# GpSimd's dispatch scatters wait for TensorE signals, and expert rows are turned two tiles ahead with four banks

**Trace summary.** The page is one execution under the profiler, slowest core; times in us unless marked ns, Lnnn a source line. Parts: engine busy times, 40 slices in busy tenths (PEclk is TensorE's granted clock), DMA queues, the critical chain, the costliest instruction groups (busy, mean ns, idle before and its releaser), DMA issues.

```text
span 503.1 us, 10869 instructions
## 1 busy us (share of the span) xinstructions
PE 343.0 (68%) x2360; PEld 261.1 (52%) x2361; DVE 357.6 (71%) x2007; ACT 215.4 (43%) x588; POOL 160.6 (32%) x214
## 2 busy tenths in 40 slices
PE   5851000009991687758486599999899988998974
PEld 4741000009991354325143355688788877787542
DVE  4958999999999558905648093466666766666687
ACT  3654100002218366527163411455555655554591
POOL 8000100000000000846718376045555555556200
PEclk9995555555555698969789799999999999999997
DMA  8404896970001100311202145745445443443994
GB/s 332 176 5 120 265 308 159 225 252 1 25 1 51 48 2 1 107 63 67 102 12 105 53 165 185 249 121 148 149 140 150 138 127 110 138 134 132 412 352 167
DMA packets 48361, 69.10 MB, mean 137 GB/s; under 512 B 10486, under 2 KB 38588, under 8 KB 46655
## 3 DMA queue, kind: packets, MB, share of 16 engines
q1 hardware_dynamic: 41423, 51.76, 33.9%
q0 software_dynamic: 6864, 16.86, 9.3%
q10 hardware_dynamic: 32, 0.02, 0.0%
HBM read 39.33 MB, written 31.24 MB: 140 GB/s over the span
## 4 chain that ended last, share of the span: by engine, by line
PE 47%; ACT 13%; DVE 10%; SPq 9%; issue 8%; another core or an unknown queue 5%; DMA 5%; DVEq 1%; ACTq 1%; POOL 0%; POOLq 0%
PE psT L1112 15%; PE psT L1010 6%; PE psD L923 5%; PE psT L1122 5%; PE psD L1102 3%; PE psT L916 3%; ACT psC L697 3%; SPq L421 2%; DMA xk<-in_x 2%; PE psC L1032 2%; SPq L426 2%; ACT back L815 2%; ACT stage L731 2%; SPq L444 1%
## 5 line engine op out<-in xcount | busy, mean ns | idle before, releaser
L1112 PE MATMUL psT<-xsT,w_now 128*128 128x128 f32 x632 | 86.5, 280 | 12.7 <-ACT xsT L797 8.4
L1112 PEld LDWEIGHTS psT<-xsT,w_now 128*128 128x128 f32 x632 | 76.6, 191 | 19.5 <-ACT xsT L797 10.9
L594 POOL DMA_INDIRECT slot_rows<-stage,slot x64 | 63.1, 985 | 63.5 <-DVE slot L1444 49.2
L1010 PE MATMUL psT<-x2T,sw 128*128 128x512 f32 x128 | 64.2, 648 | 0.5 <-DVE silu L1346 0.5
L916 PE MATMUL psT<-ident,xk 128*128 128x128 f32 x64 | 15.3, 425 | 61.0 <-DMA xk<-in_x 61.0
L606 POOL DMA_INDIRECT results<-ys_near,idx x40 | 39.4, 985 | 50.0 <-PE psT L1112 30.6
L606 POOL DMA_INDIRECT results<-ys_far,idx x39 | 38.4, 985 | 29.4 <-PE psT L1112 18.1
L1122 PE MATMUL psT<-w,hgT 128*128 x158 | 47.1, 381 | 0.7 <-DVE ys_far L1530 0.7
L916 PEld LDWEIGHTS psT<-ident,xk 128*128 128x128 f32 x64 | 13.8, 242 | 61.0 <-issue 61.0
L689 ACT ACTIVATE xT<-psT 128x512 f32<-128x512 f32 x16 | 8.7, 594 | 85.0 <-PE psT L916 85.0
L804 ACT ACTIVATE sg<-psT,w 128x128 f32<-128x128 f32 x79 | 28.9, 366 | 37.0 <-PE psT L1112 31.2
(11 more groups left out here) (244 smaller groups left out, 818.1 us busy)
## 6 DMA issues: line engine op xcount, KB each, us to landing
xs<-slot_rows SPq DMA_DIRECT2D x79, 129.0 KB
back<-results SPq DMA_DIRECT2D x8, 1024.0 KB, 12.3
slot_rows<-fill SPq DMA_DIRECT2D x32, 129.0 KB, 6.1
xc<-in_x SPq DMA_DIRECT2D x4, 1024.0 KB, 8.9
xk<-in_x SPq DMA_DIRECT2D x4, 1024.0 KB, 12.6
out<-xk SPq DMA_DIRECT2D x7, 512.0 KB, 5.1
w<-in_L_ffn_We SPq DMA_DIRECT2D x1, 2048.0 KB, 12.9
b<-in_L_ffn_be SPq DMA_DIRECT2D x1, 2048.0 KB, 7.7
```

The source lines that it names most:

```text
L594: pool.indirect_dma_start(out=slot_rows, out_offset=bass.IndirectOffsetOnAxis(ap=slot[:, w, T:T + 1], axis=0), in_=stage[:, T, :], in_offs ...
L1010: mm = pe.matmul(psT[m][w][:, :, :].rearrange("p a b -> p (a b)"), (sw1, sw3)[w][:, c, m * P:(m + 1) * P], x2T[:, g, c, :], start=(c == 0) ...
L1112: mm = pe.matmul(psH[c % 2][:, lo:lo + P], w_now[:, c % 4, k, lo:lo + I], xsT[:, c % 2, k, :], start=(k == 0), stop=(k == KC - 1))
```

**Old kernel.**

- median of 3 executions: 507.21 us (506.57 to 509.47)
- profiled execution, its own time: 504.87 us
- its span in the profile: 503.1 us
- mean granted TensorE clock: 0.827
- busy: PE, DVE, ACT, POOL: 343.0, 357.6, 215.4, 160.6 us

**Reference program.**

```python
x = x + align(ctx_1024, layernorm(x))           # x: (4, 1024, 256)
xf = layernorm(x).reshape(4096, 256)
scores = softmax(xf @ gate_w.T)                 # 16 experts in 4 groups
# keep the 2 best groups by the sum of their 2 best scores + gate_b, then the 2 best experts
weights, idx = gate(scores, gate_b)
h1 = einsum('td,edi->tei', xf, We1) + be1       # inner width 128
h3 = einsum('td,edi->tei', xf, We3) + be3
yo = einsum('tei,eid->ted', silu(h1) * h3, We2) + be2
y = einsum('te,ted->td', combine(weights, idx), yo)
z = silu(xf @ ws1 + bs1) * (xf @ ws3 + bs3) @ ws2 + bs2   # shared expert, inner width 256
out = x + (y + z).reshape(4, 1024, 256)
```

**Modification.** Each of TensorE's signals is a semaphore: `gathered` counts the context tiles, `x2_turned` the pairs of transposed tiles, `ranked` the ranked groups, `h_ready` and `z_ready` the halves of the shared expert. Before the scatters of tile T, GpSimd now waits for the counts that five tables give for T. The fill after each pair of scatters and the wait for it are gone, and `staged` is waited for once for a group of 8 tiles. In the expert loop, TensorE transposes tile c+2 in place of c+1, ScalarE copies it there too, the copies `xsT` have four buffers in place of two, and the first products `psH` four PSUM banks in place of two, so that TensorE waits for the gate of tile c-4 in place of c-2.

```diff
@@ -200,7 +200,7 @@
     b2 = place("b2", [P, E, WD], at=[prev_at])
     cursor = [stage_at]
     xs = place("xs", [P, 8, ROW], at=cursor)
-    xsT = place("xsT", [P, 2, KC, P], at=cursor)
+    xsT = place("xsT", [P, 4, KC, P], at=cursor)
     ys_near = place("ys_near", [P, 4, D], at=cursor)
     assert cursor[0] <= prev_at
     cursor = [cursor[0]]
@@ -227,7 +227,7 @@
     psN = psC[0][:, 0:E]
     psB = psC[1][:, 0:D]
     psX = [psD[h][:, 0:2, :].rearrange("p a b -> p (a b)") for h in range(2)]
-    psH = [psT[0][h][:, 0:2, :].rearrange("p a b -> p (a b)") for h in range(2)]
+    psH = [psT[0][h][:, 0:2, :].rearrange("p a b -> p (a b)") for h in range(2)] + [psC[h][:, 0:2 * P] for h in range(2)]
     psY = [psT[1][h][:, 0:2, :].rearrange("p a b -> p (a b)") for h in range(2)]
     psZ = [[psT[1][j][:, :, :].rearrange("p a b -> p (a b)") for j in range(2)], [psC[j][:, :] for j in range(2)]]
 
@@ -381,7 +381,6 @@
     zeros_ready = sem("zeros_ready")
     bs2_loaded = sem("bs2_loaded")
     passed = sem("passed")
-    paced = sem("paced")
 
     xk_dram = x.rearrange("b (c k) d -> (b c) k d", k=CH)
     xn_dram = x.rearrange("b (t p) d -> p (b t) d", p=P)
@@ -587,16 +586,30 @@
             pool.iota(tile_row[:, :], [[P, SLOT_TILES]], base=0, channel_multiplier=1,
                       allow_small_or_imprecise_dtypes=True).then_inc(tables_ready, 1)
 
+            gathered_by = {1: 17, 2: 18, 7: 23, 8: 25, 9: 26, 15: 30, 16: 32}
+            turned_by = {3: 5, 4: 6, 5: 7, 6: 8, 11: 9, 12: 10, 13: 11, 14: 12, 18: 13, 19: 14, 20: 15, 21: 16}
+            ranked_by = {7: 2, 15: 3, 22: 4}
+            h_by = {24: 8, 27: 9, 28: 10, 31: 11}
+            z_by = {10: 1, 17: 3, 25: 5, 26: 6, 29: 7, 30: 8}
+
             for T in range(TILES):
-                pool.wait_ge(routed, T // GT + 1)
-                pool.wait_ge(staged, T + 1)
+                if T % GT == 0:
+                    pool.wait_ge(routed, T // GT + 1)
+                    pool.wait_ge(staged, T + GT)
+                if T in gathered_by:
+                    pool.wait_ge(gathered, gathered_by[T])
+                if T in turned_by:
+                    pool.wait_ge(x2_turned, turned_by[T])
+                if T in ranked_by:
+                    pool.wait_ge(ranked, ranked_by[T])
+                if T in h_by:
+                    pool.wait_ge(h_ready, h_by[T])
+                if T in z_by:
+                    pool.wait_ge(z_ready, z_by[T])
                 for w in range(2):
                     pool.indirect_dma_start(
                         out=slot_rows, out_offset=bass.IndirectOffsetOnAxis(ap=slot[:, w, T:T + 1], axis=0),
                         in_=stage[:, T, :], in_offset=None).then_inc(scattered[T % GT // (GT - LAG)], 16)
-                if T:
-                    pool.wait_ge(paced, T)
-                pool.memset(aa_row[:, :], 0.0).then_inc(paced, 1)
 
             def send(i, u):
                 pool.wait_ge(y_read, 8 * i + u + 1)
@@ -792,16 +805,15 @@
                         act.wait_ge(h_done, q - 1)
                     act.activation(w_now[:, (c + 2) % 4, 1, :], w13f[:, bass.ds(E * WD + e, 2 * I)],
                                    ACT.Copy).then_inc(w_act, 1)
-                if live(i, c + 1):
-                    act.wait_ge(x_turned, q + 2)
-                    act.activation(xsT[:, (c + 1) % 2, :, :].rearrange("p c t -> p (c t)"),
-                                   psX[(c + 1) % 2], ACT.Copy).then_inc(xT_copied, 1)
+                    act.wait_ge(x_turned, q + 3)
+                    act.activation(xsT[:, (c + 2) % 4, :, :].rearrange("p c t -> p (c t)"),
+                                   psX[c % 2], ACT.Copy).then_inc(xT_copied, 1)
                 if live(i, c):
                     e = expert(act, act_expert, c)
                     act.wait_ge(h_done, q + 1)
                     if not head(i, c - 2):
                         act.wait_ge(gated, q - 1)
-                    act.activation(sg[:, c % 2, :], psH[c % 2][:, 0:P], ACT.Silu,
+                    act.activation(sg[:, c % 2, :], psH[c % 4][:, 0:P], ACT.Silu,
                                    bias=w13f[:, bass.ds(e + D, 1)]).then_inc(silu_done, 1)
 
             act.wait_ge(etab_ready, 1)
@@ -1093,11 +1105,11 @@
 
             def pe_step_of(i, c):
                 q = 8 * i + c
-                if live(i, c + 1):
-                    r = c + 1
+                if live(i, c + 2):
+                    r = c + 2
                     pe.wait_ge(xs_loaded[r % 8], 16 * (i + r // 8 + 1))
-                    if not head(i, r - 2):
-                        pe.wait_ge(xT_copied, q)
+                    if not head(i, c):
+                        pe.wait_ge(xT_copied, q + 1)
                     for k in range(KC):
                         mm = pe.transpose(psX[r % 2][:, k * P:(k + 1) * P], xs[:, r % 8, k * P:(k + 1) * P], ident[:, :])
                     mm.then_inc(x_turned, 1)
@@ -1105,12 +1117,12 @@
                     pe.wait_ge(xT_copied, q + 1)
                     pe.wait_ge(w_act, q + 1)
                     pe.wait_ge(w_dve, q + 1)
-                    if not head(i, c - 2):
-                        pe.wait_ge(gated, q - 1)
+                    if not head(i, c - 4):
+                        pe.wait_ge(gated, q - 3)
                     for lo in (0, I):
                         for k in range(KC):
-                            mm = pe.matmul(psH[c % 2][:, lo:lo + P], w_now[:, c % 4, k, lo:lo + I],
-                                           xsT[:, c % 2, k, :], start=(k == 0), stop=(k == KC - 1))
+                            mm = pe.matmul(psH[c % 4][:, lo:lo + P], w_now[:, c % 4, k, lo:lo + I],
+                                           xsT[:, c % 4, k, :], start=(k == 0), stop=(k == KC - 1))
                     mm.then_inc(h_done, 1)
                 if live(i, c + 1):
                     load_expert(pe, pe_expert, i, c + 1)
@@ -1546,7 +1558,7 @@
                     dve.wait_ge(silu_done, q + 1)
                     if not head(i, c - 4):
                         dve.wait_ge(y_done, q - 3)
-                    dve.scalar_tensor_tensor(out=hgT[:, c % 4, :], in0=psH[c % 2][:, P:2 * P],
+                    dve.scalar_tensor_tensor(out=hgT[:, c % 4, :], in0=psH[c % 4][:, P:2 * P],
                                              scalar=w13f[:, bass.ds(e + D + 1, 1)], in1=sg[:, c % 2, :],
                                              op0=ALU.add, op1=ALU.mult).then_inc(gated, 1)
 
```

**Effect.** The edit saved 3.7% of the run time.

| | before | after |
|---|---|---|
| median of 10 executions | 506.89 us (503.56 to 512.19) | 487.84 us (485.48 to 491.34) |
| ratio, 95% interval | | 0.9633 (0.9597 to 0.967) |
| profiled execution, its own time | 504.87 us | 489.07 us |
| its span in the profile | 503.1 us | 487.3 us |
| mean granted TensorE clock | 0.827 | 0.838 |

What follows compares the result with a forecast made beforehand. It took TensorE's signals, held behind GpSimd's scatters, to leave PE idle from 200 to 290 us. 18 us net there plus 6 in the expert loop make 24: 507.2 - 24 = 483 us, between 468 and 499.

Steps and rivals of the forecast that it cites:

- The routing term: Routing stage, 200 to 290 us: TensorE's signals no longer held behind scatters give 21 us back, 18 us net.
- four idle pieces of the chain of waits: Routing stage: waits of 8.30, 7.79, 5.68 and 7.63 us, 29.4 us together, shrink to about 2 us each.
- The late row loads: Before the expert loop: scatters end nearer to the loop, so its row loads come perhaps 3 us too late.
- the 6 us in the expert loop: Expert loop: earlier turning and copying plus four banks remove waits of the first products; 6 us gained, some moving to hgT.
- The strongest way to slower: Routing stage: GpSimd and TensorE in lockstep, 32 pairs each 1 us longer, scatters end past shared expert; about 515 us, slower 0.08.

Runs made afterwards that it cites:

- the routing half alone: Kernel before with GpSimd's waits for TensorE's signals in, the fills out, the expert loop as before: 492.16 us, ratio 0.9573.

**Why the prediction was right, and where it was off.**

The prediction was 483 us, a gain of 24: 21 from TensorE's signals no longer held behind a batch of scatters, less 3 for later row loads, and 6 in the expert loop. Measured were 487.84 us against 506.89, a gain of 19 us, within the range of 468 to 499.

**Main cause: GpSimd's waits for TensorE's signals in the routing stage.** With these waits in, the fills (the small memset after each pair of scatters, and the wait for it) out and the expert loop left as it was, the kernel took 492.16 us against 513.38 on the same chip, a ratio of 0.9573 (0.9514 to 0.9633). The whole change has 0.9633. With the fills taken out and no waits put in, the ratio was 0.9993 (0.9945 to 1.0041); with waits and fills both in, 0.9667. So the waits carry all of the gain that can be told from noise and the fills none, as the prediction had it.

**How it works.** In the kernel before, a transpose was over by 214.9 us, and ScalarE's copy of it into x2T, which waits for its signal alone, began at 222.57, 7.6 us later. In that kernel such copies waited 27.6 us in all, with the fills out 37.5 us, and with GpSimd waiting for the signal before it goes on 4.7 us. The prediction said that the copies start when a run of scatters ends. That is true of two of the six late copies (one of them 2.0 us after the end); the other four began inside a run, one at 244.50 while GpSimd was in the middle of a scatter and with the run lasting until 249.91. So the runs show that signals are late while GpSimd sends scatters, and that waiting for them in between makes the lateness small. They don't show where a signal is held or what lets it go. A longer fixed pause between scatters, as a rival to the waits, was not tried. The Trainium skill, DMA: Bandwidth & Descriptors, section "SWDGE vs HWDGE vs iDMA", says that GpSimd computes the descriptors of its DMAs in software and writes them itself. The trace agrees in that each scatter occupies GpSimd for 956 to 1167 ns in the kernel after.

**The routing term was nearly right, in part by luck.** The prediction expected the loop to start 18 us earlier; it starts 17.4 us earlier in the profiles. It took four idle pieces of the chain of waits, 29.4 us in all, to shrink to 8 us, but 12.9 us are left. The largest, 5.58 us, is VectorE's wait for the ranks of a group. Two things that it did not count work the other way. The same chain held two more such pieces, 3.59 and 2.14 us, so 35.1 us have become 12.9, which is 22.2 us back where 21 were expected. And TensorE, less idle (busy 75.6 of the 90 us from 200 to 290, before 58.5), has a higher granted clock there, 0.94 in place of 0.85, near 2.4 GHz for more of the time. The 96 shared-expert products of 512 columns ahead of the loop took 45.5 us in place of 50.3. The late row loads were expected to cost 3 us; TensorE waits 2.7 us for the first rows. How the rest of these gains was lost again on the way to 17.4 us was not taken apart.

**The step that failed is the 6 us in the expert loop.** It said that turning and copying one tile earlier gives the copy a step of slack, that four banks take the wait for the gate away, and that only some of the gain moves to a wait for the gated tile hgT. With the new loop and the old routing stage the ratio was 0.9992 (0.9949 to 1.0036), and 6 us would have been 0.988. The wait for the copied rows did vanish (8.4 us before). But the W2 product, idle 0.7 us before, stood idle 9.7 us after, in large part for VectorE's read of its bank. With the added banks given to W2 instead, a wait of 6.9 us for the gate took its place, and the loop lasted 141.3 us. The loop's stalls come with the result scatters: with these left out the same loop took 121.3 us in place of 140.0, with 0.6 us of waits in its middle. How they cause the stalls is argued, not shown. Late signals are one way: they would delay SiLU, gate and the read of the W2 product one after the other, and TensorE meets that chain at every bank that it uses again. Longer VectorE copies are another (27.5 us in place of 23.2), and more data moved a third. The slack was put on one of several links.

A small gain of the new loop can't be excluded. On the chip where the new loop was tried with the old routing stage, the loop lasted 140.9 us with the new order and 143.8 and 143.9 us in two kernels with the old. But the work behind it was longer with the new order. From the loop's first product to the end of the span it was 183.8 us in place of 185.4 and 184.4. The interval of the measured times allows a gain of up to 2.6 us.

**The strongest way to slower** was that GpSimd and TensorE, waiting for each other by turns, would end the scatters past the shared expert, at about 515 us. It happened in small: TensorE waits 2.7 us for the first rows in the kernel after, and 4.8 us in the profile of the kernel with the routing half alone.

**What to carry to other kernels.**

When an engine starts late for no reason that the profile names, look at what GpSimd was doing between the end of the producer and the start of the consumer. If it was sending indirect DMAs one after another, let it wait for the producer's signal before the next one. A short fill (0.18 us) between them did nothing here. Before adding buffers to one link of a pipeline, ask what makes it late: if a cause common to all links does, the wait can go to the next one, as it did here.

**What the runs showed of the hardware.**

- A signal of TensorE can reach its reader 7 to 10 us late while GpSimd sends indirect DMAs back to back: from the end of the transposes to the start of the copy it took 7.6 us with a fill after each pair, and 10.2 us without. With TensorE's signals waited for in between, the longest unexplained wait of such a copy was 2.5 us.
- Result scatters, one per tile, cost the expert loop 18.7 of 140.0 us (one execution without them), although each occupies GpSimd for only 0.98 us and no idle time in the loop is put down to their landing.
- With waits added on GpSimd alone, another engine was busier and had a higher clock. From 200 to 290 us TensorE was busy 58.5 us at a granted clock of 0.85 in the kernel before, 55.1 us at 0.79 with the fills out and no waits, 80.5 us at 0.91 with the waits, and 75.6 us at 0.94 with the waits and the new loop.
- GpSimd's scatters and some VectorE instructions held each other up. The Trainium skill, SBUF — State Buffer, section "SBUF: two separate sides", says that certain VectorE operations can keep GpSimd from writing descriptors. The trace of the kernel before has one such case among 64 scatters (below): the scatter that began 0.69 us into an operation of 1.47 us, with another behind it, took 1.62 us, where the median is 0.97. In the kernel after none of the 64 took over 1.17 us, though VectorE was busy 63 of those 98 us, so it does not happen with most operations. In the expert loop it was VectorE that waited: its weight copies take 0.29 us by themselves, and those that a scatter ran into, as at 331.88, ended 0.11 to 0.13 us after it.

```profile
294.13 1.47 DVE L1501 TENSOR_TENSOR passed_e<-tend,tile_no 128x1264 f32<-128x1264 f32 x1
294.82 1.62 POOL L594 DMA_INDIRECT slot_rows<-stage,slot  x1 [0.30 <-issue]
```

```profile
331.26 0.98 POOL L619 DMA_INDIRECT results<-ys_near,idx  x1 [1.48 <-PE psC L1124]
331.88 0.47 DVE L1549 COPY w_now<-w 128x256 f32 x1
```
